# Rounding constants of three hidden parts: one VectorE step replaced by two ScalarE steps

## The chip, the cores and the metric

The kernel runs on all eight cores of one Trainium2 chip. Each core works on two of the sixteen sequences by itself, with no exchange between cores. The time is device microseconds of the slowest core, and a time given for a kernel is the median of its runs.

## The reference

The reference is a decoder of two layers with layer norms ahead of each block: causal attention, cross attention and a butterfly feed-forward in the first layer; windowed attention with rotary embedding, cross attention with normed heads and a feed-forward with values rounded to four bits in the second. The change touches the last of these blocks alone:

```
def fp4_quant_dequant(x):            # blocks of 16 along the last dim
    scale = max(max(abs(xb)) / 6, 1e-12)
    xn = xb / scale
    q = GRID[searchsorted(MID, abs(xn))] * sign(xn) * scale   # 0 .5 1 1.5 2 3 4 6

def ffn(x, w_gate, w_up, w_down):    # 256 -> 704 -> 256
    h = silu(fp4_linear(x, w_gate)) * fp4_linear(x, w_up)
    return fp4_linear(h, w_down)     # both x and h, and the weights, are rounded
```

## The kernel before

A core holds two sequences (b = 0, 1) of 112 tokens with 256 values each. All five engines have their instructions in an order written out by hand, and semaphores order them between engines. An engine works strictly in its own order: an instruction that waits holds up all behind it.

The last feed-forward has 704 hidden values, which are made in two halves (h = 0, 1) of 352, so there are four parts (b,h) in the order (0,0), (0,1), (1,0), (1,1). Each part goes through these steps:

- TensorE makes gate and up products of the part (line 635).
- ScalarE applies Silu to the gate product (line 1035).
- VectorE multiplies it with the up product (line 1466) and runs the six steps of `powers`: the largest magnitude of each block of 16 (1419), the scale (1420), its reciprocal (1421), the quotient `xr` (1422), the quotient's power of two by a mask on its exponent bits (1423), and the rounding constant `magic`, the larger of that power and 1, times 0.75 x 2^23 (1424).
- `rounded` adds `magic` to `xr`, subtracts it again and multiplies with the scale (lines 274 to 276). GpSimd does this for the first three parts (`POOL_HALVES`), VectorE for (1,1).
- TensorE transposes the part (line 645), ScalarE copies it out of PSUM (lines 1042 and 1045), and TensorE multiplies it with the down weights (line 657).

The semaphore `m_hidden{b}{h}` counts the steps of a part: six of `powers` and three of `rounded`, together `NQX` = 9, for which the transpose waits. TensorE's order at the end is: transposes of (0,0) and (0,1), down products of both, transpose and down product of (1,0), then of (1,1). After that VectorE adds the result to X (line 1212) and two DMAs store it.

ScalarE also copies the transposed down weights out of PSUM in three lots, `m_down(0)` to `m_down(2)` (lines 1024 to 1031). The transposes use two PSUM banks in turn, banks 4 and 7 (`RING`): each new taker waits until the instruction that read that bank last is done. At the end the takers are, in order, `m_tr1`, `m_wd2` (the last lot of the down weights), `m_ht00`, `m_ht01`, `m_ht10`, `m_ht11`.

The same `powers` and `rounded` run on VectorE for the tokens ahead of this (256 values, `m_tokens`).

Of the kernel before, what the change touches and what calls it, by code (L numbers as in the profile page):

```python
# [16 lines left out]
ACT = mybir.ActivationFunctionType  # L17
# [4 lines left out]
B, T, D = 16, 112, 256  # L22
# [11 lines left out]
FH = FF // 2  # L34
# [9 lines left out]
NQX = 9  # L44
EXPONENT = 0x7F800000
ROUND = 0.75 * 2.0 ** 23
# [21 lines left out]
def bcast(ap, dim, n):  # L68

    shape = list(ap.shape)  # L70
    shape.insert(dim, n)
    return ap.unsqueeze(dim).broadcast_to(shape)
# [47 lines left out]
def build(nc, a, out):  # L120
    with ExitStack() as ctx:
        def sb(name, shape, dt=F32):
            return ctx.enter_context(nc.sbuf_tensor(name, shape, dt))

        s = Sems(nc, ctx)
# [30 lines left out]
        rstd = sb("rstd", [T, NB])  # L156
        logvar = sb("logvar", [T, NB])
        eps = sb("eps", [128, 2])
        identb = sb("identb", [T, T], BF16)
        causalb = sb("causalb", [T, T], BF16)  # L160
        a_bqs = sb("a_bqs", [HS, 1])
# [14 lines left out]
        part = sb("part", [128, 2 * KD * T])  # L176
# [54 lines left out]
        h_prod = [h_prods[:, b, :] for b in range(NB)]  # L231
        h_q, h_magic = [[V[0:T, b].rearrange("p t h d -> p (t h d)")[:, i * FF:(i + 1) * FF] for b in range(NB)] for i in range(2)]
        h_xr = [K[0:T, b].rearrange("p m t -> p (m t)")[:, 0:FF] for b in range(NB)]
        hqT = [d_lowA[:, b * 672:(b + 1) * 672].rearrange("p (t q) -> p t q", t=NTD) for b in range(NB)]
        t_sc, t_rs = [sb("t_sc%d" % i, [T, NB, FF // BLK]) for i in range(2)]


        POOL_HALVES = tuple((b, h) for b in range(NB) for h in range(2))[:-1]
# [29 lines left out]
        def blocks(ap):  # L268
            return ap.rearrange("p (n e) -> p n e", e=BLK)

        def rounded(engine, sem, done, dst, sc, xr, magic):

            steps = (
                lambda: engine.tensor_tensor(xr, xr, magic, ALU.add),  # L274
                lambda: engine.tensor_tensor(xr, xr, magic, ALU.subtract),
                lambda: engine.tensor_tensor(dst, xr, bcast(sc, 2, BLK), ALU.mult))
            for n, step in enumerate(steps):
                engine.wait_ge(s(sem), done + n)
                step().then_inc(s(sem), 1)


        def tensor(pe):
            ring, pairs = [0], [0]

            def take(name):

                bank = RING[ring[0] % 2]
                ring[0] += 1
                pe.wait_ge(*bk.emptied(bank, name))
                return bank  # L290
# [348 lines left out]
            def m_turn_hidden(b, h):  # L639

                bank = take(f"m_ht{b}{h}")
                pe.wait_ge(s(f"m_hidden{b}{h}"), NQX)
                for i, t in enumerate(HALF_TILES[h]):
                    n = min(128, FF - t * 128)
                    last = pe.transpose(PS[0:n, bank, i * T:(i + 1) * T], h_q[b][:, t * 128:t * 128 + n], ident[0:T, 0:T])
                last.then_inc(*bk.full(f"m_ht{b}{h}"))
# [204 lines left out]
            m_product(1, 0)  # L851
            m_product(1, 1)
            m_turn_hidden(0, 0)
            m_turn_hidden(0, 1)
            m_down(0, 0)
            m_down(0, 1)
            m_turn_hidden(1, 0)
            m_down(1, 0)
            m_turn_hidden(1, 1)
# [3 lines left out]
        def scalar(act):  # L863
# [7 lines left out]
            def copy(name, dst, src):  # L871
                act.wait_ge(*bk.filled(name))
                act.activation(dst, src, ACT.Copy).then_inc(*bk.read(name))  # L873
# [148 lines left out]
            def m_down(j):  # L1022
                name = f"m_wd{j}"
                bank = PS[:, bk.at(name), :].rearrange("p (t d) -> p t d", t=2)
                if j < 2:
                    copy(name, m_wdT[:, 2 * j:2 * j + 2, :], bank)
                else:
                    n = FF - 5 * 128
                    act.wait_ge(*bk.filled(name))
                    act.activation(m_wdT[:, 4, :], bank[:, 0, :], ACT.Copy)  # L1030
                    act.activation(m_wdT[0:n, 5, :], bank[0:n, 1, :], ACT.Copy).then_inc(*bk.read(name))

            def m_gate(b, h):
                act.wait_ge(s("m_gates"), 2 * b + h + 1)
                act.activation(h_gate[b][:, h * FH:(h + 1) * FH], PS[0:T, bk.at(f"m_p{b}{h}"), 0:FH], ACT.Silu).then_inc(s("m_silu"), 1)

            def m_turned(b, h):
                name, tiles = f"m_ht{b}{h}", HALF_TILES[h]
                whole = len(tiles) - (1 if h else 0)
                src, dst = PS[:, bk.at(name), 0:whole * T].rearrange("p (t q) -> p t q", q=T), hqT[b][:, tiles[0]:tiles[0] + whole, :]  # L1040
                act.wait_ge(*bk.filled(name))
                last = act.activation(dst, src, ACT.Copy)
                if h:
                    rest = FF - 128 * tiles[-1]
                    last = act.activation(hqT[b][0:rest, tiles[-1], :], PS[0:rest, bk.at(name), whole * T:(whole + 1) * T], ACT.Copy)  # L1045
                last.then_inc(*bk.read(name))

            def gate_exponentials():
                for i, sign in enumerate((1.0, -1.0)):
                    last = act.activation(x_gate[:, i, :], col["x_g"][0:T, :], ACT.Exp, scale=sign)  # L1050
                last.then_inc(s("gate_exp"), 1)
# [14 lines left out]
            a_weighted(0)  # L1066
            act.wait_ge(s("ld_xaux"), 16)
            gate_exponentials()
            context_keys(1, 1)
            deviation(1, 0)  # L1070
# [109 lines left out]
            turned_in("m", 1)  # L1180
            m_gate(0, 1)
            m_down(1)
            m_gate(1, 0)
            m_turned(0, 0)
            m_gate(1, 1)
            m_down(2)
            m_turned(0, 1)
            m_turned(1, 0)
# [3 lines left out]
        def vector(v):  # L1192
# [218 lines left out]
                v.tensor_tensor(Q[:, b], bcast(c_q[:, b, :].rearrange("p (m t) -> p m t", m=KD), 2, R), bcast(bcast(pmask, 2, T), 1, KD),  # L1411
                                ALU.mult).then_inc(s("c_q"), 1)

            def powers(sem, src, sc, rs, xr, magic):

                steps = (
                    lambda: v.tensor_reduce(sc, src, AX.X, ALU.max, apply_absolute_value=True),
                    lambda: v.tensor_scalar(sc, sc, 1.0 / 6.0, 1e-12, ALU.mult, ALU.max),  # L1420
                    lambda: v.reciprocal(rs, sc),
                    lambda: v.scalar_tensor_tensor(out=xr, in0=src, scalar=BELOW, in1=bcast(rs, 2, BLK), op0=ALU.mult, op1=ALU.mult),
                    lambda: v.tensor_scalar(magic.bitcast(I32), xr.bitcast(I32), EXPONENT, None, ALU.bitwise_and),
                    lambda: v.tensor_scalar(magic, magic, 1.0, ROUND, ALU.max, ALU.mult))  # L1424
                for n, step in enumerate(steps):
                    if n:
                        v.wait_ge(s(sem), n)
                    step().then_inc(s(sem), 1)
# [32 lines left out]
            def m_hidden(b, h):  # L1461

                name, part, scales = f"m_p{b}{h}", slice(h * FH, (h + 1) * FH), slice(h * FH // BLK, (h + 1) * FH // BLK)
                v.wait_ge(*bk.filled(name))
                v.wait_ge(s("m_silu"), 2 * b + h + 1)
                v.tensor_tensor(h_prod[b][:, part], PS[0:T, bk.at(name) + 1, 0:FH], h_gate[b][:, part], ALU.mult).then_inc(*bk.read(name))
                v.wait_ge(*bk.done(name))
                xr, magic = blocks(h_xr[b][:, part]), blocks(h_magic[b][:, part])
                powers(f"m_hidden{b}{h}", blocks(h_prod[b][:, part]), t_sc[:, b, scales], t_rs[:, b, scales], xr, magic)
                if (b, h) not in POOL_HALVES:  # L1470
                    rounded(v, f"m_hidden{b}{h}", NQX - 3, blocks(h_q[b][:, part]), t_sc[:, b, scales], xr, magic)

            v.memset(eps[:, 0:1], LN_EPS)
            v.memset(eps[:, 1:2], RMS_EPS).then_inc(s("eps"), 1)
            for b in range(NB):
                norm_sums(0, b, (s("ld_x%d" % b), 16))
# [151 lines left out]
            norm(5, 1)  # L1628
            m_tokens(1)
            m_hidden(0, 0)  # L1630
            m_hidden(0, 1)
            m_hidden(1, 0)
            m_hidden(1, 1)
            add("m_o0", 0)
# [3 lines left out]
        def gpsimd(gp):  # L1638
# [63 lines left out]

            def m_hidden(b, h):
                part, scales = slice(h * FH, (h + 1) * FH), slice(h * FH // BLK, (h + 1) * FH // BLK)
                rounded(gp, f"m_hidden{b}{h}", NQX - 3, blocks(h_q[b][:, part]), t_sc[:, b, scales], blocks(h_xr[b][:, part]), blocks(h_magic[b][:, part]))

            gp.memset(V[:], 0.0).then_inc(s("v_zeros"), 1)
            gp.memset(P[:], 0.0).then_inc(s("p_zeros"), 1)
# [24 lines left out]
            c_ones(1)  # L1733
            m_weights(5)
            m_hidden(0, 0)
            m_hidden(0, 1)
            m_hidden(1, 0)


# [16 lines left out]
        @block.scalar  # L1756
        def _(act):
            scalar(act)

        @block.vector  # L1760
        def _(v):
            vector(v)
# [130 lines left out]
```

## Time and profile before

| | |
|---|---|
| median of 3 runs | 228.32 us (227.77 to 228.69) |
| the profiled execution's own time | 227.95 us |
| span of its slowest core (core 0) | 226.2 us |
| spans of the eight cores | 223.0 to 226.2 us |
| mean granted TensorE clock, core 0 | 0.962 |
| busy: PE, DVE, ACT, POOL | 81%, 66%, 50%, 45% |

The span is the time from the first to the last instruction of a core; the time of the execution is 1.75 us longer. In the profile PE is TensorE, PEld its weight loads, DVE VectorE, ACT ScalarE and POOL GpSimd. L1424 is line 1424 of the kernel. The granted clock is given as a share of full speed: 1.00 is 2.4 GHz and 0.50 is 1.2 GHz. Times in the rows are counted from the start of the span, and they are of core 0 where nothing else is said.

### The profile page before, as it was taken

To read this page: it belongs to the slowest core of one execution; us is meant where nothing else is said; L and a number is where in the kernel's file an instruction comes from. 1 tells how busy PE (TensorE), PEld (TensorE's weight loads), DVE (VectorE), ACT (ScalarE), POOL (GpSimd) and SP (SyncE) were. 2 spreads that over 40 slices of the span, in tenths; PEclk is the share of its full clock that TensorE was granted. 3 is DMA by queue.
4 is the path that set the end of the run, shared out by engine and by line. 5 is a ranking of instruction groups with operands and counts; after the bars stand their busy time and mean duration, and the time that the engine had idled before them with its cause. 6 is when DMAs were issued, how large, how long until landed. Compare 5 with 4: busy or idle time off the path is not lost.

```text
span 226.2 us, 3833 instructions; the slowest of 8 cores (223.0 to 226.2 us)
## 1 busy us (share of the span) xinstructions
PE 183.4 (81%) x1382; PEld 120.4 (53%) x1382; DVE 149.3 (66%) x317; ACT 112.3 (50%) x361; POOL 102.1 (45%) x72
## 2 busy tenths in 40 slices
PE   0798968799996049868999987798999999897693
PEld 0664743455654034637978654466664565454352
DVE  2223553887879999999766774567555234789970
ACT  3333218566658075353933755635736577542301
POOL 9300199999999602196763910003800610004720
PEclk9999999999999857999999999889999999999889
DMA  6999999000000000000000000000000000000000
GB/s 129 309 338 331 332 353 331 39 0 3 0 3 0 0 1 0 3 0 1 3 1 3 0 0 0 3 0 1 3 0 0 4 0 3 0 3 0 0 13 27
DMA packets 2258, 12.66 MB, mean 56 GB/s; under 512 B 256, under 2 KB 960, under 8 KB 1600
## 3 DMA queue, kind: packets, MB, share of 16 engines
q1 hardware_dynamic: 2096, 12.21, 16.7%
q8 instruction: 11, 0.18, 0.3%
q10 hardware_dynamic: 144, 0.21, 0.3%
q14 instruction: 7, 0.06, 0.1%
HBM read 12.19 MB, written 0.23 MB: 55 GB/s over the span
## 4 chain that ended last, share of the span: by engine, by line
PE 46%; DVE 21%; ACT 10%; DMA 10%; issue 6%; POOL 4%; SPq 2%; ACTq 0%; DVEq 0%; POOLq 0%
DMA pk_up<-up 10%; PE PS L569 5%; PE PS L394 4%; PE PS L657 3%; PE PS L475 3%; PE PS L465 3%; ACT P L916 3%; DVE negmax L1274 3%; PE PS L536 3%; PE PS L585 3%; PE PS L410 2%; POOL f_lowA L1651 2%; PE PS L384 2%; DVE PT L1287 2%; PE PS L431 2%
## 5 line engine op out<-in xcount | busy, mean ns | idle before, releaser
L916 ACT ACTIVATE P<-PS,negmax 112x112 f32<-112x112 f32 x64 | 28.7, 461 | 15.0 <-DVE negmax L1274 9.9
L1690 POOL TENSOR_TENSOR pk_xown<-pk_xown 128x704 f32<-128x704 f32 x6 | 10.1, 1676 | 50.6 <-DVE pk_xown L1452 50.6
L394 PE MATMUL PS<-pk_base,P 112*125 112x112 f32 x128 | 18.5, 285 | 4.8 <-issue 1.6
L394 PEld LDWEIGHTS PS<-pk_base,P 112*125 112x125 f32 x128 | 15.5, 188 | 11.9 <-issue 4.7
L1274 DVE TENSOR_REDUCE negmax<-PS 112x2 f32<-112x224 f32 (+1 forms) x32 | 19.7, 656 | 1.9 <-PE PS L384 1.9
L1287 DVE COPY PT<-PS 125x448 f32<-125x448 f32 x32 | 18.5, 614 | 2.2 <-PE PS L394 2.2
L384 PE MATMUL PS<-K,Q 64*112 64x487 f32 x64 | 18.1, 642 | 0.7 <-ACT P L916 0.6
L1688 POOL TENSOR_TENSOR pk_xown<-pk_fp,m_sc 128x704 f32<-128x704 f32 x6 | 8.4, 1399 | 14.6 <-DVE m_sc L1445 14.3
L274 POOL TENSOR_TENSOR K<-K,V 112x352 f32<-112x352 f32 x3 | 2.7, 889 | 25.8 <-DVE V L1424 25.8
L1015 ACT ACTIVATE PT<-PS 125x896 f32<-125x896 f32 x12 | 10.8, 914 | 4.9 <-PE PS L569 4.9
L916 ACT ACTIVATION_READ_ACCUMULATOR P<-PS,negmax 112x1 f32 x64 | 13.1, 204 | 0.0
L569 PE MATMUL PS<-Q,c_K 64*125 64x448 f32 x48 | 11.4, 574 | 0.0
L304 PE MATMUL PS<-pk_base,xn 112*128 112x112 f32 x20 | 4.1, 299 | 8.1 <-DMA pk_first<-first 6.8
L873 ACT ACTIVATE xnT<-PS 128x224 f32<-128x224 f32 x12 | 4.3, 357 | 12.5 <-PE PS L304 9.8
L1692 POOL TENSOR_TENSOR pk_xown<-pk_xown 128x704 f32<-128x704 f32 x6 | 10.1, 1685 | 0.5
L635 PE MATMUL PS<-pk_up,xnT 128*112 128x352 f32 x32 | 9.8, 459 | 0.0
L423 PE MATMUL PS<-pk_base,wide 112*128 112x112 f32 x12 | 2.4, 318 | 8.8 <-DVE PT L1287 8.8
L867 ACT ACTIVATE logvar<-meanvar,eps 112x1 f32<-112x1 f32 x12 | 3.5, 292 | 12.0 <-DVE meanvar L1198 12.0
L1680 POOL TENSOR_TENSOR d_w<-d_w,pk_down 128x2048 f32<-128x2048 f32 x2 | 9.0, 4514 | 0.2
L657 PE MATMUL PS<-pk_down,d_lowA 128*112 128x256 f32 (+1 forms) x24 | 7.8, 476 | 1.3 <-ACT d_lowA L1045 0.8
L1390 DVE TENSOR_REDUCE negmax<-PS 112x4 f32<-112x448 f32 x8 | 4.9, 622 | 6.1 <-PE PS L509 6.1
L977 ACT ACTIVATE pk_up<-PS,negmax 112x112 f32<-112x112 f32 x24 | 8.2, 365 | 1.5 <-DVE negmax L1390 1.5
(210 smaller groups left out, 475.4 us busy)
## 6 DMA issues: line engine op xcount, KB each, us to landing
pk_fp<-fp SPq DMA_DIRECT2D x1, 2112.0 KB, 34.4
pk_up<-up SPq DMA_DIRECT2D x1, 2084.0 KB, 21.9
pk_down<-down SPq DMA_DIRECT2D x1, 2072.0 KB, 27.5
pk_xown<-xown SPq DMA_DIRECT2D x1, 1282.0 KB, 13.1
pk_rope<-rope SPq DMA_DIRECT2D x1, 1024.0 KB, 29.0
pk_cross<-cross SPq DMA_DIRECT2D x1, 768.0 KB, 14.7
pk_ctx<-ctx SPq DMA_DIRECT2D x1, 750.0 KB, 8.0
pk_xaux<-xaux SPq DMA_DIRECT2D x1, 649.0 KB, 9.8
```

The source lines that it names most:

```text
L384: last = pe.matmul(PS[0:T, bank + i, 0:T + TC], Q[strip(i), b, u // 2, masked(u % 2, j), :], K[strip(i), b, u // 2, :], start=True, stop=True)
L394: last = pe.transpose(PS[0:KT, bank, t * T:(t + 1) * T], P[:, g % 2 + 2 * i, t * KT:(t + 1) * KT], ident[0:T, 0:T])
L569: last = pe.matmul(PS[0:KT, bank + i, 0:R * T], c_K[strip(i), b, m, t * KT:(t + 1) * KT], Q[strip(i), b, m].rearrange("p c t -> p (c t)"), ...
L635: last = pe.matmul(PS[0:T, bank + gu, 0:FH], xnT[:, k, tokens(b)], m_wgu[:, k, gu * FF + h * FH:gu * FF + (h + 1) * FH], start=k == 0, sto ...
L657: last = pe.matmul(PS[0:T, SUMS[b], 0:D], hqT[b][0:n, t, :], m_wdT[0:n, t, :], start=t == 0, stop=t == NTD - 1)
L916: last = act.activation(P[:, r, at:at + n], PS[0:T, bk.at(name) + i, lo:lo + n], ACT.Exp, bias=negmax[:, b, u, r, w:w + 1], accum_out=den[ ...
L1015: act.activation(PT[0:KT, at:at + 2, :], PS[0:KT, bk.at(name):bk.at(name) + 2, 0:R * T], ACT.Exp).then_inc(*bk.read(name))
L1274: last = v.tensor_reduce(negmax[:, b, u, g % 2::2, w], PS[0:T, bank:bank + 2, lo:hi], AX.X, ALU.max, negate=True)
L1287: v.tensor_copy(tiles, PS[0:KT, bk.at(name), 0:(NK + 1) * T].rearrange("p (t q) -> p t q", q=T)).then_inc(*bk.read(name))
L1680: gp.tensor_tensor(new[:], new[:], d_part, ALU.add).then_inc(s("d_folded"), 1)
L1690: gp.tensor_tensor(xr, xr, magic, ALU.add).then_inc(s("m_rounded"), 1)
L1692: gp.tensor_tensor(xr, xr, magic, ALU.subtract).then_inc(s("m_rounded"), 1)
```

## The change

For the three parts that GpSimd rounds, VectorE stops behind its fifth step. ScalarE makes the constant from the power p in two instructions, in place: Relu(ROUND x p - ROUND), with the bias -ROUND read from a new column `below` that VectorE fills at its start, and then a Copy that adds ROUND. The two count on the part's semaphore, so these parts have ten steps: GpSimd waits for one more, and so does the transpose. In ScalarE's order the pair of (0,0) stands behind `m_down(1)`, that of (0,1) behind the Silu of (1,0), and that of (1,0) behind the Silu of (1,1) and ahead of `m_down(2)`. Part (1,1) and the tokens stay as they are.

```
-                pe.wait_ge(s(f"m_hidden{b}{h}"), NQX)
+                pe.wait_ge(s(f"m_hidden{b}{h}"), NQX + ((b, h) in POOL_HALVES))
...
+            def m_magic_steps(b, h):
+                part = slice(h * FH, (h + 1) * FH)
+                magic = h_magic[b][:, part]
+                act.wait_ge(s(f"m_hidden{b}{h}"), 5)
+                act.activation(magic, magic, ACT.Relu, scale=ROUND, bias=below[0:T, 0:1]).then_inc(s(f"m_hidden{b}{h}"), 1)
+                act.wait_ge(s(f"m_hidden{b}{h}"), 6)
+                act.activation(magic, magic, ACT.Copy, bias=ROUND).then_inc(s(f"m_hidden{b}{h}"), 1)
...
             m_gate(0, 1)
             m_down(1)
+            m_magic_steps(0, 0)
             m_gate(1, 0)
+            m_magic_steps(0, 1)
             m_turned(0, 0)
             m_gate(1, 1)
+            m_magic_steps(1, 0)
             m_down(2)
             m_turned(0, 1)
             m_turned(1, 0)
...
-                for n, step in enumerate(steps):
+                for n, step in enumerate(steps[:last]):
...
-                powers(f"m_hidden{b}{h}", blocks(h_prod[b][:, part]), t_sc[:, b, scales], t_rs[:, b, scales], xr, magic)
-                if (b, h) not in POOL_HALVES:
+                on_pool = (b, h) in POOL_HALVES
+                powers(f"m_hidden{b}{h}", blocks(h_prod[b][:, part]), t_sc[:, b, scales], t_rs[:, b, scales], xr, magic, 5 if on_pool else 6)
+                if not on_pool:
                     rounded(v, f"m_hidden{b}{h}", NQX - 3, blocks(h_q[b][:, part]), t_sc[:, b, scales], xr, magic)
...
             v.memset(eps[:, 0:1], LN_EPS)
+            v.memset(below[:], -ROUND)
...
-                rounded(gp, f"m_hidden{b}{h}", NQX - 3, blocks(h_q[b][:, part]), ...
+                rounded(gp, f"m_hidden{b}{h}", NQX - 2, blocks(h_q[b][:, part]), ...
```

## Rows read from the trace of the kernel before

**Rows 1.** Chain that ended last, in time order: start, length (us), work or gap.

```profile
198.94 0.02 issue
...
213.68 4.46 PE PS L657 x12
...
223.44 0.42 DVE X L1212
```

**Rows 2.** Timeline of TensorE: start, length (us), instruction, [idle before, and releaser].

```profile
210.50 0.36 PE L645 MATMUL PS<-pk_base,V 112*128 112x112 f32 x2
213.10 0.58 PE L645 MATMUL PS<-pk_base,V 112*128 112x112 f32 x4 [2.24 <-POOL V L276]
```

**Rows 3.** Timeline of GpSimd, parts (0,0), (0,1) and a row of (1,0).

```profile
206.38 0.93 POOL L274 TENSOR_TENSOR K<-K,V 112x352 f32<-112x352 f32 x1 [24.46 <-DVE V L1424]
207.38 0.93 POOL L275 TENSOR_TENSOR K<-K,V 112x352 f32<-112x352 f32 x1
208.39 0.95 POOL L276 TENSOR_TENSOR V<-K,t_sc 112x352 f32<-112x352 f32 x1
209.99 0.94 POOL L274 TENSOR_TENSOR K<-K,V 112x352 f32<-112x352 f32 x1 [0.66 <-DVE V L1424]
...
212.01 0.95 POOL L276 TENSOR_TENSOR V<-K,t_sc 112x352 f32<-112x352 f32 x1
...
214.49 0.81 POOL L275 TENSOR_TENSOR K<-K,V 112x352 f32<-112x352 f32 x1
```

**Rows 4.** Timeline of VectorE, from part (0,0) to the end of part (1,1).

```profile
205.02 0.53 DVE L1422 SCALAR_TENSOR_TENSOR K<-h_prods,t_sc 112x352 f32<-112x352 f32 x1
205.58 0.34 DVE L1423 TENSOR_SCALAR V<-K 112x352 int32<-112x352 int32 x1
205.96 0.34 DVE L1424 TENSOR_SCALAR V<-V 112x352 f32<-112x352 f32 x1
206.21 0.52 DVE L1466 TENSOR_TENSOR h_prods<-PS,Q 112x352 f32<-112x352 f32 x1
...
207.32 0.18 DVE L1420 TENSOR_SCALAR t_sc<-t_sc 112x22 f32<-112x22 f32 x1
...
207.86 0.83 DVE L1422 SCALAR_TENSOR_TENSOR K<-h_prods,t_sc 112x352 f32<-112x352 f32 x1
208.72 0.81 DVE L1423 TENSOR_SCALAR V<-K 112x352 int32<-112x352 int32 x1
...
212.35 0.81 DVE L1423 TENSOR_SCALAR V<-K 112x352 int32<-112x352 int32 x1
...
214.55 0.78 DVE L1420 TENSOR_SCALAR t_sc<-t_sc 112x22 f32<-112x22 f32 x1
...
218.45 0.53 DVE L276 TENSOR_TENSOR V<-K,t_sc 112x352 f32<-112x352 f32 x1
```

**Rows 5.** Timeline of ScalarE: a Silu, a copy of a transpose, the last weights.

```profile
207.15 0.46 ACT L1035 ACTIVATE Q<-PS 112x352 f32<-112x352 f32 x1 [1.93 <-PE PS L635]
210.90 0.36 ACT L1042 ACTIVATE d_lowA<-PS 128x224 f32<-128x224 f32 x1 [3.28 <-PE PS L645]
...
211.49 0.39 ACT L1030 ACTIVATE pk_down<-PS 128x256 f32<-128x256 f32 x1
211.75 0.38 ACT L1031 ACTIVATE pk_down<-PS 64x256 f32<-64x256 f32 x1
```

**Rows 6.** ScalarE's groups by line and form: count, busy us, mean ns, idle us.

```profile
L942 ACT ACTIVATE pk_up<-f_g,pk_up 128x257 f32<-128x257 f32 x8 | 3.4, 502 | 7.0 <-DVE f_g L1356 7.0
...
L997 ACT ACTIVATE c_scr<-c_scr 128x375 f32<-128x375 f32 x4 | 2.1, 517 | 0.1
```

**Rows 7.** Half microseconds: busy us of PE, PEld, DVE, ACT, POOL; clock; DMA.

```profile
213.50:214.00 0.50, 0.50 (x4) 0.39 (x3) 0.47 (x3) 0.29 (x1) 0.39 (x1) 0.57 0.00 0
...
216.50:217.00 0.50, 0.50 (x3) 0.38 (x2) 0.43 (x3) 0.00 (x0) 0.00 (x0) 0.51 0.00 0
```

**Rows 8.** Timeline of TensorE on core 6, the same twelve down products.

```profile
211.78 3.07 PE L657 MATMUL PS<-pk_down,d_lowA 128*112 128x256 f32 x12
```

More of the change, by code:

```diff
@@ L158, in build @@
         eps = sb("eps", [128, 2])
+        below = sb("below", [128, 1])
         identb = sb("identb", [T, T], BF16)
@@ L1412, in c_queries, with powers @@
                                 ALU.mult).then_inc(s("c_q"), 1)
-            def powers(sem, src, sc, rs, xr, magic):
+            def powers(sem, src, sc, rs, xr, magic, last=6):
                 steps = (
@@ L1704, in m_hidden @@
                 part, scales = slice(h * FH, (h + 1) * FH), slice(h * FH // BLK, (h + 1) * FH // BLK)
-                rounded(gp, f"m_hidden{b}{h}", NQX - 3, blocks(h_q[b][:, part]), t_sc[:, b, scales], blocks(h_xr[b][:, part]), blocks(h_magic[b][:, part]))
+                rounded(gp, f"m_hidden{b}{h}", NQX - 2, blocks(h_q[b][:, part]), t_sc[:, b, scales], blocks(h_xr[b][:, part]), blocks(h_magic[b][:, part]))
             gp.memset(V[:], 0.0).then_inc(s("v_zeros"), 1)
```

## The prediction

> **What bounds the kernel now.** I read the chain of waits from its end first, and in it only what follows the products of the last feed-forward. The reader is to see in it that TensorE's transpose of part (0,1) starts the last stretch at 213.10 us, that 4.46 us of products follow it, and that from there TensorE's own order runs to the last addition at 223.44 [rows 1, 2]. So the change is worth what it does to that one start. TensorE's timeline shows the gap ahead of it: the transpose of part (0,0) at 210.50 takes 0.36, then nothing for 2.24 us, and the row names GpSimd's last rounding step [rows 2]. GpSimd's timeline agrees: its third step of part (0,1) starts 212.01 and takes 0.95, so it ends 212.96, and 0.14 later TensorE starts [rows 2, 3].
>
> VectorE's timeline shows why GpSimd is no earlier. Line 1424, which the change removes three times, takes 0.34; but next to it line 1422 takes 0.83 instead of 0.53 and line 1423 takes 0.81 instead of 0.34 [rows 4]. Both start under a running GpSimd step and end just after it: 208.69 is 0.38 after GpSimd's 208.31, and 209.53 is 0.19 after its 209.34 [rows 3, 4]. Line 1420 shows the same from both sides: started at 207.32, 0.06 ahead of a GpSimd step, it takes 0.18; started at 214.55, 0.06 behind one, it takes 0.78 and ends 0.03 after it [rows 3, 4]. GpSimd's steps hardly suffer from this: 0.93 and 0.95. So a VectorE step of this kind waits for the GpSimd step that started before it. The Trainium skill has this as a rule (SBUF — State Buffer, Who interferes with whom): an exclusive lock on a shared pair of ports, taken by whoever starts first. That agrees with the two cases of line 1420.
>
> ScalarE's timeline I read for its order, because the new instructions queue there. Before, the last two copies of the down weights (lines 1030 and 1031) run at 211.49 and 211.75 and end 212.13, long ahead of 213.10 [rows 5].
>
> **The change part by part.** *The new pair of instructions.* No row has exactly their form. Relu, SBUF to SBUF, with a bias from memory, is nearest to line 942, which has a scale from memory: 502 ns for 257 elements. Line 997, SBUF to SBUF with constants, has 517 ns for 375 [rows 6]. By 942 plus 95 elements at the slope of the ScalarE rows (lines 1042 at 224 and 1035 at 352: 0.36 and 0.46, so 0.8 ns each [rows 5]) Relu takes 0.58. Copy with a constant is line 997 less 23 elements, 0.50. From below both could be 0.46, as line 1035 has from PSUM; from above both 0.58. I take 0.58 and 0.50, since these rows share the memory or the operand.
>
> The Trainium skill (ScalarE: Activation LUTs, What ACT_TABLE_LOAD costs) gives 280 or 186 ns plus 0.833 ns per element, so 0.57 and 0.48 by an estimate from that page, 0.03 less for the pair. Its Rules for kernel authors would leave maxima and additions on VectorE, which speaks against this change.
>
> *From the end of line 1423 to GpSimd's start.* Before: 0.04 to line 1424, its 0.34, then 0.08, so 0.46 (205.92 to 206.38) [rows 3, 4]. After: 0.02 for ScalarE to wake (the chain's gap between VectorE and ScalarE, [rows 1]), 0.58, 0.03 between two dependent ScalarE steps (line 997 was idle 0.1 over its four, [rows 6]), 0.50 and 0.07 for GpSimd: 1.20. Every part's GpSimd work starts 0.74 later against line 1423.
>
> *What VectorE gains.* Without line 1424 the next part starts 0.38 earlier. Lines 1466 to 1420 keep their distances: line 1420 starts 1.02 after the end of line 1423 and lasts 0.18, so it ends as GpSimd's first step starts (1.20) and is ahead of it by 0.18. Line 1422 starts at 1.56, under GpSimd's first step (1.20 to 2.13), and ends 0.38 behind it, 2.51. Line 1423 starts under the second (2.20 to 3.13) and ends 0.19 behind it. One part thus takes 1.20 + 0.93 + 0.07 + 0.93 + 0.19 = 3.32 from line 1423 to the next line 1423. From 205.92 (part (0,0), unchanged) that gives 209.24 for part (0,1) and 212.56 for part (1,0), against 209.53 and 213.16 before [rows 4]. VectorE gains 0.60 over two parts, not 0.76, and less than ScalarE's pair costs GpSimd.
>
> *GpSimd.* Part (0,1) starts 209.24 + 1.20 = 210.44 and takes 2.97 as before (209.99 to 212.96) [rows 3]: 213.41, 0.45 later. By this alone TensorE's transpose would start at 213.55.
>
> *What is queued behind the new waits.* ScalarE works in order. Behind the pair of part (0,0) stands the Silu of part (1,0), which before starts 207.15 [rows 5]; the pair ends 205.92 + 1.13 = 207.05, so it costs nothing (0.10 of cover; beyond that 1.5 us until VectorE multiplies with it). Behind the pair of part (0,1), done 210.37, stands the copy of the (0,0) transpose at 210.90: hidden by TensorE. Behind the pair of part (1,0) stand the two copies of the last down weights. They used to run at 211.49; now they wait for line 1423 at 212.56. And TensorE's transpose of (0,1) needs them: two banks take turns in the ring (m_wd2, m_ht00, m_ht01), so m_ht01 goes to the bank that these copies must empty. The second instruction of the pair starts 212.56 + 0.02 + 0.58 + 0.03 = 213.19; the copies follow 0.37 behind that (line 1031 starts 0.13 before line 1030 ends, so 0.50 less 0.13) and take 0.64 (211.49 to 212.13) [rows 5]: 214.20. With 0.14 for TensorE the transpose starts at 214.34 instead of 213.10: **1.24 us late**, and not GpSimd but ScalarE's queue is named there. This is the main term.
>
> *What the clock gives back.* The granted clock of this core is at its lower level (0.50, 1.2 GHz) from about 213.57 to 216.99: its mean is 0.57 in the half microsecond from 213.5 and 0.51 in that from 216.5, at whose end it is back at 2.4 GHz [rows 7]. It falls after TensorE's 2.24 us of idleness, in which the change does nothing but lengthen it, so I keep the fall where it is. The twelve products take 4.46 here and 3.07 on core 6, which has no such stretch [rows 1, 8]: 1.39 lost over the 3.31 us from 213.68, 0.42 per us. Of the added wait 0.77 (213.57 to 214.34) passes at the lower level, where waiting costs less work: 0.32 comes back. Bounds: nothing comes back on a core whose fall comes after the wait; 0.52 (0.42 of 1.24) if all of the wait lies behind the fall.
>
> *The rest.* The constant in `below` is one tiny fill at the start of VectorE, where it next waits for the input: nothing, and 0.2 (line 1420's size) if uncovered. Relu brings no table load in the diff. VectorE's own last part starts earlier, and ahead of the change it ended 218.98 [rows 4], before its transpose needed it: nothing to gain at the end. GpSimd's part (1,0) starts 212.56 + 1.20 = 213.76 and, at up to 2.97, ends by 216.73, before TensorE comes to it.
>
> **Sum.** 1.24 - 0.32 = +0.92 on the profiled execution, whose own time is 227.95: 228.87. That execution lies 0.37 below the median of the runs shown, 228.32, so for the median I say 229.2. Every 0.1 on the pair enters three times (twice through GpSimd, once through the queue), so its bounds (0.92 and 1.16 against 1.08) move the start by -0.5 to +0.25. With the clock's bounds the likeliest case's own range is +0.2 to +1.5, 228.5 to 229.8.
>
> **Rivals.** *VectorE runs into GpSimd earlier.* If the pair takes 0.92, GpSimd's first step starts 1.03 behind line 1423, and line 1420 (at 1.02) can lose the race, as it does at 214.55. It then ends 1.99; line 1422 starts 0.36 later under the second step, and line 1423 ends under the third at 4.17. A part takes 0.85 more, the start moves by 2.8 (to 215.88, with the shorter pair in the queue), and 1.0 comes back by the clock: +1.8, 230.1. For it speaks the margin of 0.18 or less; against it the rows of SBUF forms.
>
> *The queue is not what is waited for: not slower.* If lines 1422 and 1423 ran free of GpSimd (0.53 and 0.34), a part would take 2.46 (1.65 from line 1466 to 1422, 0.53, 0.03, 0.34, less 0.09 of overlap, as line 1466 at 206.21 under line 1424) [rows 4], line 1423 of (1,0) would end 210.84 and the copies at 212.5. GpSimd would then set the start, 207.12 + 2.97 + 0.07 + 2.97 + 0.14 = 213.27, and with the clock the time is 228.4. It decides at 211.3: line 1423 of (1,0) must end by then for the copies not to be waited for. Against it stand the two times that line 1423 takes 0.81 [rows 4]. The Trainium skill (Perfetto Trace Analysis, Optimizing Scalar/DVE Operations) says that offloading to ScalarE may help where VectorE is saturated; by it the 0.38 of each part would be gain, and 228.32 - 0.76 = 227.6 if the two ahead of the transpose counted in full.
>
> *The clock gives nothing back.* The phase of the fall differs between executions. On a slowest core whose lower stretch begins only after 214.35 all of 1.24 stays: 229.6; if a core without such a stretch gets one, up to 1.39 comes on top for that core.
>
> **How the numbers follow.** Forecast 0.60; blocked line 1420 0.10; no return from the clock 0.17; not slower 0.13, 0.05 of it faster by over 0.5%. About 0.5% (1.1 us) is what a measurement of this kernel can tell. Of the forecast's 0.60 some 0.15 lie above +1.1, so slower 0.15 + 0.10 + 0.17 = 0.42; faster 0.05; within it 0.53. The range 228.3 to 230.3 leaves out the ends of the first two rivals.
>
> **What would show it.** Line 1424 stands once at 352 elements on VectorE; two new ScalarE steps of some 0.58 and 0.50 in each of three parts; line 1422 and line 1423 still stretched; the copies of the down weights behind the third pair, near 213.6; the idle ahead of the (0,1) transpose near 3.5 us and ended by ScalarE. I am wrong if that gap stays near 2.2, if line 1420 is stretched to 0.8 or more, or if the lower clock moves with the transpose.

## The result and the profile after

The changed kernel takes 230.41 us (median), the kernel before 228.32. One run of the kernel before took 245.45 us in a slower state of the chip, so the ratio is taken over the fast runs: 1.0114, with a 95% interval from 1.0092 to 1.0136, slower by about 1.1% (the two medians alone are 0.9% apart). The prediction said 229.2 with a range of 228.3 to 230.3, so it had the sign and less than half of the loss, and the time lies 0.1 us above the range.

The slowest core of the profiled execution is core 0, with a span of 228.4 us. Line numbers have moved: the mask step (1423 before) is line 1436, the quotient (1422) line 1435, and GpSimd's steps (274 to 276) are 275 to 277. Since executions differ in the work ahead of the last feed-forward, positions are counted from here on from the end of the mask step of part (0,0). That end is 205.92 before [rows 4] and 205.06 + 0.34 = 205.40 after.

TensorE's timeline of the changed kernel shows the result in two rows, the transpose of (0,1) and the twelve down products:

```profile
214.19 1.01 PE L646 MATMUL PS<-pk_base,V 112*128 112x112 f32 x4 [3.85 <-ACT pk_down L1032]
214.99 5.39 PE L658 MATMUL PS<-pk_down,d_lowA 128*112 128x256 f32 x12
```

The idle gap has grown from 2.24 to 3.85 us and its releaser is now ScalarE's copy of the down weights, no longer GpSimd [rows 2]. The transpose starts 214.19 - 205.40 = 8.79 behind the mask step, against 213.10 - 205.92 = 7.18 before: 1.61 later. And from there the work itself is slower: 1.01 and 5.39 against 0.58 [rows 2] and 4.62, the row of the same products before:

```profile
213.51 4.62 PE L657 MATMUL PS<-pk_down,d_lowA 128*112 128x256 f32 x12
```

ScalarE's timeline shows the pair of part (1,0) and what stands behind it:

```profile
212.49 0.59 ACT L1054 ACTIVATE V<-V,below 112x352 f32<-112x352 f32 x1 [1.40 <-DVE V L1436]
213.10 0.50 ACT L1056 ACTIVATE V<-V 112x352 f32<-112x352 f32 x1
213.51 0.36 ACT L1031 ACTIVATE pk_down<-PS 128x256 f32<-128x256 f32 x1
213.77 0.36 ACT L1032 ACTIVATE pk_down<-PS 64x256 f32<-64x256 f32 x1
```

The pair takes 0.59 and 0.50. The copies, at 211.49 and 211.75 before [rows 5], run at 213.51 and 213.77, right behind it.

VectorE's timeline, the mask step of (0,0), then the scale, the quotient and the mask step of (0,1), and the mask step of (1,0):

```profile
205.06 0.34 DVE L1436 TENSOR_SCALAR V<-K 112x352 int32<-112x352 int32 x1
...
206.43 0.18 DVE L1433 TENSOR_SCALAR t_sc<-t_sc 112x22 f32<-112x22 f32 x1
...
206.96 0.98 DVE L1435 SCALAR_TENSOR_TENSOR K<-h_prods,t_sc 112x352 f32<-112x352 f32 x1
207.98 0.95 DVE L1436 TENSOR_SCALAR V<-K 112x352 int32<-112x352 int32 x1
...
211.50 0.95 DVE L1436 TENSOR_SCALAR V<-K 112x352 int32<-112x352 int32 x1
```

The scale step is not held (0.18), but both long steps are held for longer than before: 0.98 and 0.95 instead of 0.83 and 0.81 [rows 4]. GpSimd's timeline of the same stretch and its end of part (0,1):

```profile
206.63 0.93 POOL L275 TENSOR_TENSOR K<-K,V 112x352 f32<-112x352 f32 x1 [25.22 <-ACT V L1056]
207.64 1.09 POOL L276 TENSOR_TENSOR K<-K,V 112x352 f32<-112x352 f32 x1
208.81 0.79 POOL L277 TENSOR_TENSOR V<-K,t_sc 112x352 f32<-112x352 f32 x1
...
212.33 0.79 POOL L277 TENSOR_TENSOR V<-K,t_sc 112x352 f32<-112x352 f32 x1
```

The second step takes 1.09 where it took 0.93, and the third 0.79 where it took 0.95 [rows 3]. VectorE's quotient ends 207.94, 0.30 after GpSimd's second step started: so GpSimd's step is held too, the one that starts under VectorE's. The 0.95 of the third step before was the same hold.

Last, the granted clock in stretches from the fall to the rise (columns as in rows 7, the clock third from the end):

```profile
213.00:213.50 0.50, 0.00 (x0) 0.00 (x0) 0.47 (x2) 0.47 (x2) 0.12 (x1) 0.73 0.00 0
...
214.00:217.00 3.00, 2.81 (x9) 2.34 (x10) 2.89 (x4) 0.72 (x3) 2.23 (x3) 0.50 0.00 0
217.00:219.50 2.50, 2.50 (x7) 1.35 (x6) 1.20 (x3) 0.00 (x0) 0.00 (x0) 0.50 0.00 0
...
220.00:220.50 0.50, 0.50 (x4) 0.19 (x2) 0.08 (x1) 0.00 (x0) 0.00 (x0) 0.95 0.00 0
```

The clock falls at about 213.23, while TensorE is still idle, and stays at 0.50 until about 220.05: 6.8 us, twice the stretch of before [rows 7]. Of the eight cores of this execution four have such a double stretch and four a single one of 3.4 us. On the four double ones, the slowest core among them, the last addition comes 20.3 to 20.4 behind the mask step; on the others 18.8 to 19.1; before it was 17.5 on the seven cores with a low stretch and 16.7 on core 6 without one.

The chain of waits after, from ScalarE's copies to the last addition, has the same order as before [rows 1], with ScalarE in GpSimd's place ahead of it:

```profile
213.60 0.27 ACT pk_down L1031
213.87 0.27 ACT pk_down L1032
...
215.20 5.18 PE PS L658 x12
...
225.68 0.42 DVE X L1225
```

So on core 0 the end (225.68 - 205.40 = 20.28, before 223.44 - 205.92 = 17.52) came 20.28 - 17.52 = 2.76 later by this count, 1.61 of it by the late start and 1.15 by slower work behind it. The span grew by 2.2 only, as the work ahead was 0.5 quicker in this execution (205.40 against 205.92).

### The profile page after: what moved, and what is told of

It is laid out like the page before. It is cut to its first block, busy times and chain, and to the rows that moved or that the text cites. A ratio compares the mean times of both kernels' runs of the same rounds, so it can differ in the third digit from the quotient of the medians.

```text
span 228.4 us, 3837 instructions; the slowest of 8 cores (224.8 to 228.4 us)
## 1 busy us (share of the span) xinstructions
PE 186.1 (81%) x1382; PEld 122.7 (54%) x1382; DVE 150.0 (66%) x315; ACT 115.6 (51%) x367; POOL 102.3 (45%) x72
## 4 chain that ended last, share of the span: by engine, by line
PE 46%; DVE 22%; ACT 11%; DMA 9%; issue 6%; POOL 2%; SPq 2%; ACTq 0%; DVEq 0%; POOLq 0%
DMA pk_up<-up 9%; PE PS L570 5%; PE PS L395 4%; PE PS L658 4%; PE PS L476 3%; PE PS L466 3%; ACT P L917 3%; DVE negmax L1287 3%; PE PS L537 3%; PE PS L586 3%; PE PS L411 2%; POOL f_lowA L1666 2%; PE PS L385 2%; DVE PT L1300 2%; PE PS L432 2%
## 5 line engine op out<-in xcount | busy, mean ns | idle before, releaser
L395 PE MATMUL PS<-pk_base,P 112*125 112x112 f32 x128 | 19.3, 293 | 4.7 <-issue 1.6
L395 PEld LDWEIGHTS PS<-pk_base,P 112*125 112x125 f32 x128 | 16.3, 196 | 11.8 <-issue 4.7
L1225 DVE TENSOR_TENSOR X<-PS,X 112x256 f32<-112x256 f32 x8 | 3.4, 423 | 9.8 <-PE PS L658 7.0
L658 PE MATMUL PS<-pk_down,d_lowA 128*112 128x256 f32 (+1 forms) x24 | 8.6, 512 | 1.3 <-ACT d_lowA L1046 0.8
```

Source lines behind the costliest of these rows:

```text
L395: last = pe.transpose(PS[0:KT, bank, t * T:(t + 1) * T], P[:, g % 2 + 2 * i, t * KT:(t + 1) * KT], ident[0:T, 0:T])
L658: last = pe.matmul(PS[0:T, SUMS[b], 0:D], hqT[b][0:n, t, :], m_wdT[0:n, t, :], start=t == 0, stop=t == NTD - 1)
```

## The experiments

The theory after the result: GpSimd's part (0,1) is late by 0.68 since ScalarE's pair is slower than VectorE's one step; the queue behind the pair of (1,0) adds the rest of 1.61; and the longer gap brings the second low stretch, which is as large a part of the loss. The rivals: the lateness of GpSimd alone, with the rest by chance of one execution; or a cost of the pairs that has nothing to do with the gap.

The table shows what the runs gave: start of the (0,1) transpose, time of the twelve down products and start of the last addition, on the slowest core of each profile, the positions counted from the end of the mask step of part (0,0); and the ratio to the kernel before on the same chip. The kernel before itself measured 227.57 to 228.32 in these comparisons, so the ratios say more than the medians.

| kernel | start | products | last addition | ratio (95%) |
|---|---|---|---|---|
| before | 7.18 | 4.62 | 17.52 | 1 |
| changed | 8.79 | 5.39 | 20.28 | 1.0114 (1.0092 to 1.0136) |
| copies ahead of the pair of (1,0) | 7.87 | 4.62 | 18.20 | 1.0022 (0.9997 to 1.0048) |
| only (0,0) and (0,1) on ScalarE | 7.85 | 4.43 | 18.18 | 1.0035 (1.0016 to 1.0054) |
| only (1,0), pair ahead of the copies | 8.99 | 5.46 | 20.55 | 1.0135 (1.0103 to 1.0167) |
| only (1,0), pair behind the copies | 7.18 | 4.68 in two pieces | 17.78 | 1.0014 (1.0005 to 1.0024) |
| changed, 12 idle products | 9.95 | 3.07 | 18.70 | 1.0043 (1.0026 to 1.0060) |
| changed, 9 idle products | 8.79 | 3.07 | 17.60 | 0.9993 (0.9975 to 1.0012) |
| before, 7 idle products | 7.80 | 3.07 | 16.73 | 0.9968 (0.9956 to 0.9980) |
| before, 5 idle products | 7.19 | 3.07 | 18.36 | 0.9990 (0.9974 to 1.0006) |
| only (1,0) behind, 7 idle products | 7.81 | 3.07 | 16.74 | 0.9961 (0.9945 to 0.9978) |
| copies ahead, 6 idle products | 7.87 | 3.07 | 16.64 | 0.9956 (0.9941 to 0.9971) |

**The queue alone taken away.**

```
             m_gate(1, 1)
+            m_down(2)
             m_magic_steps(1, 0)
-            m_down(2)
```

> The changed kernel with one move: the last copies of the down weights stand ahead of the pair of part (1,0) in ScalarE's order. Queue theory (the pair of (1,0) holds up the copies on which the (0,1) transpose waits): the transpose no longer waits for ScalarE but for GpSimd, whose part (0,1) ends 0.68 later than before the change, so the idle gap ahead of it falls from 3.85 to about 2.9 us, no core has a low clock stretch of twice 3.4 us, and the median is 228.6 to 229.3. Rival (GpSimd's lateness alone, the queue is hidden): the gap stays at 3.85 and the time near 230.4.

Measured: 228.41 us, ratio 1.0022. TensorE's transpose of (0,1), on core 3:

```profile
213.62 0.61 PE L646 MATMUL PS<-pk_base,V 112*128 112x112 f32 x4 [2.92 <-POOL V L277]
```

The gap is 2.92 and GpSimd ends it, as the queue theory had it; on no core does the low stretch last longer than 3.4 us. One line moved takes about four fifths of the loss away (0.22% left of 1.14%), within what was expected as a ratio (228.6 to 229.3 is 1.0012 to 1.0043 of 228.32).

**The two halves of the change.** Only part (1,0) on ScalarE, at the change's place; and only parts (0,0) and (0,1).

```
+        ACT_PARTS = ((1, 0),)            # the other run: ((0, 0), (0, 1))
...
-            m_magic_steps(0, 0)
...
-            m_magic_steps(0, 1)
```

> One part of the change alone: only part (1,0) has its constant from ScalarE, at the change's place ahead of the last copies of the down weights; (0,0) and (0,1) stay on VectorE, so GpSimd's part (0,1) ends as before the change. Queue theory: the (0,1) transpose waits for the copies and starts about 1.8 us later than before the change (line 1423 of (1,0) at 7.24 us behind that of (0,0), plus 1.7), later even than in the whole change (1.6), with double low stretches on some cores: 230.2 to 230.9. Rival (GpSimd's lateness is the loss): the start is as before and the time 228.0 to 228.5.

> The other part alone: (0,0) and (0,1) have their constants from ScalarE, (1,0) stays on VectorE, so nothing new stands ahead of the last copies of the down weights. Queue theory: only GpSimd's lateness is left, the transpose of (0,1) starts about 0.7 later than before the change, the gap is 2.9 us, and the median 228.6 to 229.3, as for the move of the copies. Rival (GpSimd's lateness and the pairs' delay are all of it): near 230.4.

Measured: 230.80 us (ratio 1.0135) for (1,0) alone, 228.43 (1.0035) for the other two. In the first, TensorE and ScalarE on core 2:

```profile
215.45 1.01 PE L647 MATMUL PS<-pk_base,V 112*128 112x112 f32 x4 [4.04 <-ACT pk_down L1033]
216.25 5.46 PE L659 MATMUL PS<-pk_down,d_lowA 128*112 128x256 f32 x12
```

```profile
213.74 0.59 ACT L1055 ACTIVATE V<-V,below 112x352 f32<-112x352 f32 x1 [1.59 <-DVE V L1435]
214.36 0.50 ACT L1057 ACTIVATE V<-V 112x352 f32<-112x352 f32 x1
214.76 0.36 ACT L1032 ACTIVATE pk_down<-PS 128x256 f32<-128x256 f32 x1
```

GpSimd's part (0,1) is on time here (it ends 7.04 behind the mask step, as before), and still the transpose starts 1.8 late: the pair waits for VectorE, and the copies for the pair. One of the three parts makes the whole loss (the intervals of 1.0135 and 1.0114 overlap). Four of its cores have the double low stretch. The other two parts cost what GpSimd's lateness costs, and agree with the run above.

**The same pair, behind the copies.**

> Only part (1,0) has its constant from ScalarE, and its pair stands behind the last copies of the down weights. By the theory of queue and gap nothing ahead of the (0,1) transpose is touched: its start and gap stay as before the change; VectorE's part (1,1) starts 0.38 earlier but is not waited for on cores with a low stretch: 228.1 to 228.5, the same as before. Rival (less work on VectorE pays when nothing is queued behind the pair): 227.7 or less.

Measured: 227.95 us, ratio 1.0014. The start is the old one (7.18), so the loss of (1,0) came from its place. VectorE's saving brings nothing: its last rounding step of part (1,1) ends 13.05 behind the mask step of (0,0), as before. The last addition is even 0.26 later, and on core 1 TensorE and ScalarE show it:

```profile
214.85 3.47 PE L659 MATMUL PS<-pk_down,d_lowA 128*112 128x256 f32 x8 [0.21 <-ACT d_lowA L1047]
```

```profile
213.73 0.50 ACT L1057 ACTIVATE V<-V 112x352 f32<-112x352 f32 x1
214.13 0.43 ACT L1044 ACTIVATE d_lowA<-PS 128x336 f32<-128x336 f32 x1
```

The copy of the (0,1) transpose now queues behind the pair, and eight of the twelve products wait 0.21 for it.

**The clock taken away.** Idle products on TensorE between the transposes of (0,0) and (0,1), into the PSUM bank that the down products of b = 0 overwrite later. The profile shows each such product as two instructions, so nine are x18 there, and the twelve down products in its rows are six calls.

```
             m_turn_hidden(0, 0)
+            pe.wait_ge(*bk.emptied(SUMS[0], "m_o0"))
+            for i in range(n):
+                pe.matmul(PS[0:T, SUMS[0], 0:D], xnT[:, i % 2, tokens(1)], m_wgu[:, i % 2, 0:D], start=True, stop=True)
             m_turn_hidden(0, 1)
```

> The changed kernel with twelve idle products (their result is overwritten) on TensorE between the transposes of (0,0) and (0,1), so the engine is busy in most of the gap while the (0,1) transpose starts as late as in the change. Clock theory (about half of the loss is the low clock after the longer gap): the twelve down products take about 3.1 instead of 5.4 us, no core shows the low stretch there, and the median is 227.5 to 228.3. Rival (the late start itself is the loss, the clock comes on top by chance of one execution): the time falls by 0.5 us at most, 229.9 to 230.4.

> As the changed kernel with twelve idle products, but with nine (their result is overwritten), so that they end ahead of the moment at which the (0,1) transpose can start; the twelve took 1.17 us beyond it. Clock theory: the start is that of the change (8.8 us behind line 1423 of (0,0)) and the last addition comes at about 17.5 there, as before the change, against 20.3 in the change: within 0.3% of the kernel before. Rival (idle products cost more than their place): like the run with twelve, 0.4% above it.

Measured: 228.69 us (ratio 1.0043) with twelve, 227.75 (0.9993) with nine. TensorE with nine, on core 7: the idle products, the transpose and the down products.

```profile
210.29 4.05 PE L654 MATMUL PS<-pk_up,xnT 128*112 128x256 f32 x18
214.30 0.60 PE L647 MATMUL PS<-pk_base,V 112*128 112x112 f32 x4
214.74 3.07 PE L665 MATMUL PS<-pk_down,d_lowA 128*112 128x256 f32 x12
```

Twelve were too many: they pushed the transpose to 9.95, and the time missed the expectation by 0.4 us, though the products fell to 3.07. With nine the start is that of the change, 8.79, no core shows a low stretch in the products, and the last addition comes at 17.60 instead of 20.28. The changed kernel is then level with the kernel before. So a clock that stays up gives back 2.68 us, nearly the 2.76 by which core 0 ended later (17.60 against 20.28). That includes the low stretch which the kernel before has as well, which the next run takes away alone. Core 6 of the kernel before has none and comes to 16.73, so with the clock high on both sides the change still ends 0.87 later. That is less than its late start of 1.61, for core 6 waits 0.58 for VectorE ahead of the (1,1) transpose, and the changed kernel does not. The other 1.89 of the 2.76 is the clock: 2.68, less the 0.79 that the low stretch costs before (17.52 against 16.73).

> The kernel before the change with seven idle products (their result is overwritten) on TensorE in its 2.24 us gap. Clock theory: the low stretch that seven of eight cores showed goes, the twelve down products take 3.07 instead of 4.6 us, and the transpose of (1,1) then waits for VectorE as core 6 did: the last addition comes 0.8 us earlier, 227.3 to 227.8. Rival (the clock falls for another reason than this gap, or the added products delay the transpose): 228.1 to 228.7.

> The kernel before the change with five idle products instead of seven (their result is overwritten), ending ahead of the transpose, which seven delayed by 0.6 us. Theory (with the clock high, VectorE's part (1,1) is what the end waits for): no gain over seven, 0.3% below the kernel before; the transpose of (0,1) starts at its old place. Rival: the 0.6 us come off the end, 0.5% below the kernel before.

Measured: 226.67 us with seven (ratio 0.9968; the kernel before 227.57 in these comparisons), 227.69 with five (0.9990). Seven bring the last addition to 16.73, as core 6 of before had it without a low stretch. Five bring nothing, though they leave the start at 7.19. The last rows of TensorE on core 7 with five say why:

```profile
218.15 0.57 PE L646 MATMUL PS<-pk_base,V 112*128 112x112 f32 x4 [0.57 <-DVE V L277]
219.50 3.76 PE L664 MATMUL PS<-pk_down,d_lowA 128*112 128x256 f32 x8 [0.77 <-ACT d_lowA L1053]
```

TensorE reaches the (1,1) transpose early, waits 0.57 there for VectorE and 0.77 for ScalarE, and on four cores the clock falls there instead: the last products take 3.76 in place of 2.13. The expected reason (VectorE bounds the end) holds for the other four cores; on these the low stretch came back later, which neither theory had.

**The pieces together.**

> The two together: only (1,0) on ScalarE, its pair behind the copies, and seven idle products in the gap (their result is overwritten). With the clock high the transpose of (1,1) waits for VectorE, so there the step taken off VectorE should count: 0.2 to 0.4 below the kernel before with idle products alone, 227.0 to 227.5. Rival (VectorE's saving is lost again to GpSimd's steps running later under it): equal to the kernel before with idle products alone.

> The changed kernel with both of its supposed harms taken away: the last copies of the down weights ahead of the pair of (1,0), and six idle products (their result is overwritten) in the gap. Theory of queue, GpSimd and clock: the (0,1) transpose starts 0.68 later than before the change (GpSimd), the products run at the full clock, and the end falls with that of the kernel before with idle products to within 0.3 us: about 1 us below the kernel before, 226.3 to 227.2 if that measures 227.6. Rival (the change has a further cost, the pairs themselves or VectorE's longer stalls): no better than the kernel before.

Measured: 226.76 us (ratio 0.9961) and 226.86 (0.9956). The first equals the kernel before with seven idle products (last addition 16.74 against 16.73): its rival was right. VectorE's mask step of (1,1) ends 0.47 earlier, but GpSimd's part (1,0) now runs later and holds that step and the next one, and nothing is left at VectorE's last rounding step. VectorE on core 4:

```profile
215.56 0.83 DVE L1443 TENSOR_SCALAR V<-K 112x352 int32<-112x352 int32 x1
216.43 0.82 DVE L1444 TENSOR_SCALAR V<-V 112x352 f32<-112x352 f32 x1
...
218.41 0.53 DVE L279 TENSOR_TENSOR V<-K,t_sc 112x352 f32<-112x352 f32 x1
```

Both steps take 0.34 in the kernel before with seven idle products. The last row ends 13.07 behind the mask step of (0,0), against 13.06 there, and the (1,1) transpose starts at 13.21 in both.

The second is the change with both harms removed. It is below the kernel before, but that is the idle products' doing, since the kernel before gains as much from them (0.9968, intervals overlap). Both beat the kernel before and the change. What stays of the change itself, with queue and clock out of the way, is nothing that these runs can measure.

## Why the prediction was wrong, step by step

- **The bound and the named step: right.** The transpose of (0,1) sets the end, the copies of the last down weights behind the pair of (1,0) set its start, and ScalarE is named there. Moving the copies gave back 0.92 of the 1.61 (8.79 to 7.87).
- **The pair: right.** Forecast 0.58 and 0.50, measured 0.59 and 0.50. The Trainium skill's figures (ScalarE: Activation LUTs, What ACT_TABLE_LOAD costs) give an estimate of 0.57 and 0.48, and this trace is within 0.02 of both.
- **Line 1420 ahead of GpSimd: right**, 0.18 and not held; the rival in which it is held fell.
- **The step of a part: 3.32 forecast, 3.53 measured**, so 7.05 to the mask step of (1,0) instead of 6.64, and the start 1.61 late instead of 1.24. The sentence that failed is that GpSimd's steps hardly suffer, read from 0.93 and 0.95. Steps of different kind were compared: unhindered the third takes 0.79. GpSimd's second step is held for 0.16 (1.09 against 0.93), and what VectorE waits for is that step's end. The rest is 1.23 for 1.20 of GpSimd's start. The Trainium skill (SBUF — State Buffer, Who interferes with whom) has the hold in both directions, whoever starts first; the trace agrees, with 0.16 for GpSimd.
- **What the clock gives back: wrong in sign, and the step that failed.** The forecast kept one low stretch at its place and took 0.32 off the loss. In the changed kernel the clock fell 0.96 us before TensorE started again (213.23, start 214.19), and on this core and three others it stayed low for a second stretch; the work behind the start then cost 1.15 more than before, not 0.32 less. The step from -0.32 to +1.15 is 1.47, against 0.37 by the start. (The forecast's price of 0.42 per us sets 4.46 of the chain against 3.07 of a timeline row; the rows of both cores, 4.62 and 3.07 over 3.41 us, give 0.45, which would have made the 0.32 a 0.35.) The four cores with a double stretch are those on which the clock fell earliest (7.83 to 8.14 behind the mask step; 8.18 to 8.92 on the others), and so it is with only (1,0), pair ahead of the copies (7.37 to 8.21; 8.59 to 9.02). With gaps of 2.92 no core of two runs had one; with 3.85 and 4.04 four of eight had.
- **Faster only by an unhindered VectorE, or no return from the clock: rivals.** The first fell. The second is nearest to what happened, but was priced at 229.6 for a lower stretch that comes late; a second stretch stood in no case. So the range ended 0.1 too low.

That a second stretch comes from the longer gap is shown by the runs with idle products, with the copies moved and with the pair of (1,0) alone. What decides on a single core whether it comes is read only from where the fall lay, in the profiles of two kernels, and was not tried by itself.

## What to carry to other kernels

Work moved to an idle engine is priced by what stands behind it in that engine's order: here two copies of 0.4 us, which waited for VectorE through the new pair, made most of the late start. When a change lengthens an idle gap of TensorE, price the work behind the gap at the lower clock for as long as it could stay there, twice the stretch seen included, and do not take the clock as giving back a part of the wait. An idle gap of a few microseconds ahead of the last stretch can be worth filling with products that nobody reads, if the clock does not then fall in the gaps behind it: here seven took 0.3% off and five took nothing.

## What the runs showed of the hardware that was not expected

- Ahead of the last addition, the low clock lasted 3.4 us on four cores of the changed kernel and 6.8 on the other four, in one execution; the kernel before had 3.4 on seven cores and none on the eighth.
- Seven idle products ahead of the last stretch took 0.3% off the kernel before; five took none, since the clock then fell in the gaps behind, on four cores.
- The phase of the fall differs from core to core: 7.83 to 8.92 behind the same instruction on the eight cores of one execution. The Trainium skill (TensorE: Matmul & The Clock Gate, What's actually happening) says that the gate's timing runs freely and is not reset by a kernel's start, with which this agrees.
- A VectorE quotient and a GpSimd step of 352 elements hold each other in turn: 0.98 instead of 0.52 for the one, 1.09 instead of 0.93 for the other. So a step that VectorE saves can be lost again as GpSimd's steps come to lie under other steps of VectorE: 0.83 and 0.82 instead of 0.34 each.
